# Combining expert results in 512-column products, with three loops written out

**Profile.** How to read it: one execution, slowest core, us unless ns; L and a number is a source line. 1 busy time by engine, 2 the same in 40 slices (tenths; PEclk the granted TensorE clock), 3 DMA queues, 4 the chain that set the end, 5 groups by cost and what they waited for, 6 DMA issues and landing times. The chain is left out here.

```text
span 3059.8 us, 54442 instructions
## 1 busy us (share of the span) xinstructions
PE 2811.3 (92%) x20800; PEld 1996.5 (65%) x20800; DVE 2189.3 (72%) x3071; ACT 1506.6 (49%) x2548; POOL 747.3 (24%) x849
## 2 busy tenths in 40 slices
PE   8969999999999999576999999999999996999998
PEld 4633333333333333255888888888888875999998
DVE  8967777777777775276788888878888863555554
ACT  4532777777777777354223322322222323665564
POOL 4530121212121212264222222222222220111111
PEclk9986999999999999788999999999999998999999
DMA  6775454545454541473334444433344335565653
GB/s 211 265 231 75 87 90 86 91 87 91 86 91 86 92 85 37 132 251 118 78 91 98 113 96 92 91 91 84 91 116 102 91 84 200 200 218 196 214 200 111
DMA packets 350176, 378.63 MB, mean 124 GB/s; under 512 B 19380, under 2 KB 302392, under 8 KB 339512
## 3 DMA queue, kind: packets, MB, share of 16 engines
q1 hardware_dynamic: 350008, 376.38, 48.8%
HBM read 215.62 MB, written 159.91 MB: 123 GB/s over the span
## 5 line engine op out<-in xcount | busy, mean ns | idle before, releaser
L653 DVE TENSOR_REDUCE att_mx<-att_row_ps 128x1 f32<-128x1024 f32 (+7 forms) x768 | 709.9, 954 | 240.9 <-PE att_row_ps L729 228.8
L615 ACT ACTIVATE att_probs<-att_col_ps 128x512 f32<-128x512 f32 (+3 forms) x1536 | 674.1, 492 | 320.1 <-PE att_col_ps L751 307.8
L1267 PE MATMUL disp_ring<-moe_phi,moe_xfT 128*128 (+1 forms) x4096 | 485.0, 277 | 26.1 <-ACT disp_kept L1230 23.5
L1267 PEld LDWEIGHTS disp_ring<-moe_phi,moe_xfT 128*128 128x128 f32 x4096 | 478.4, 193 | 45.1 <-ACT disp_kept L1230 31.1
L726 PE MATMUL att_row_ps<-att_k,att_q 96*128 96x512 bf16 (+3 forms) x1536 | 455.1, 340 | 54.5 <-DMA att_k<-parts 25.5
L1235 ACT ACTIVATE disp_probs<-disp_probs 128x1024 f32<-128x1024 f32 x128 | 135.3, 1057 | 740.0 <-DVE disp_probs L1167 740.0
L1254 POOL TENSOR_TENSOR disp_probs<-disp_probs,disp_inverse 128x1024 f32<-128x1024 f32 x128 | 301.3, 2354 | 790.5 <-DVE disp_inverse L1183 790.5
L1279 PE MATMUL disp_slots_ps<-moe_xf,disp_probs 128*128 128x256 f32 x2048 | 465.0, 380 | 5.6 <-POOL disp_probs L1254 5.6
L751 PE MATMUL att_col_ps<-att_q,att_k 99*128 99x512 bf16 (+3 forms) x1536 | 450.8, 332 | 18.4 <-ACT att_probs L615 18.3
L1279 PEld LDWEIGHTS disp_slots_ps<-moe_xf,disp_probs 128*128 128x128 f32 x2048 | 380.6, 191 | 53.3 <-POOL disp_probs L1254 6.6
L751 PEld LDWEIGHTS att_col_ps<-att_q,att_k 99*128 99x128 bf16 x1536 | 141.8, 97 | 333.2 <-issue 223.4
(11 more groups left out here) (118 smaller groups left out, 3670.6 us busy)
## 6 DMA issues: line engine op xcount, KB each, us to landing
logits<-disp_kept SPq DMA_DIRECT2D x128, 512.0 KB, 5.3
comb_rows<-logits SPq DMA_DIRECT2D x64, 1024.0 KB, 5.1
parts<-qkv_parts SPq DMA_DIRECT2D x64, 384.0 KB, 2.8
att_q<-parts SPq DMA_DIRECT2D x192, 128.0 KB, 5.2
att_k<-parts SPq DMA_DIRECT2D x192, 128.0 KB, 7.6
v_ones<-qkv_v_ones SPq DMA_DIRECT2D x16, 1024.0 KB, 5.5
att_v<-v_ones SPq DMA_DIRECT2D x32, 512.0 KB, 9.9
att_T<-att_o_sb SPq DMA_DIRECT2D x32, 512.0 KB, 3.1
```

The source lines that it names most:

```text
L615: ins = act.activation(probs[i][:, h, 0:width], col_ps[slot][:, 0:width], ACT.Exp, scale=float(HD) ** -0.5)
L653: ins = dve.tensor_reduce(dst, src, AX.X, ALU.max)
L1267: ins = pe.matmul(ring[slot][:, b, :], xfT[:, e, b * S + t * P:b * S + (t + 1) * P], phi_sb[:, e, bass.ds(c * P, P)], start=(e == 0), stop ...
```

**Timings so far.**

| quantity | value |
|---|---:|
| Time, median of 3 (lowest to highest) | 3067.93 us (3065.85 to 3072.39) |
| Profiled execution: its time, its span | 3061.59 us, 3059.8 us |
| PE busy | 2811.3 us, 92% of the span |
| DVE busy | 2189.3 us, 72% |
| ACT busy | 1506.6 us, 49% |
| Combine, 2560 to 3059 us: PE / DVE / ACT busy | 482.65 / 268.23 / 280.39 us |
| Granted TensorE clock in that stretch | 0.98 |
| One quotient on ACT (128x256, L1497) | 474 ns, 64 times |

**Computes.**

```python
x = x + _layernorm(_L0_attn_ref(_layernorm(x), W_packed, b_packed, W_out, b_out))
x = x + _layernorm(_L0_ffn_ref(_layernorm(x), phi, W, b))

def _L0_ffn_ref(x, phi, W, b):
    logits = jnp.einsum('bmd,dnp->bmnp', x, phi)
    dispatch = jax.nn.softmax(logits, axis=0)
    combine = jax.nn.softmax(logits.reshape(bsz, m, n * p), axis=-1).reshape(bsz, m, n, p)
    slots = jnp.einsum('bmd,bmnp->bnpd', x, dispatch)
    y = jnp.einsum('bnpd,nde->bnpe', slots, W) + b[None, :, None, :]
    out = jnp.einsum('bnpd,bmnp->bmd', y, combine)
    return out
```

**Patch.** The high and low parts of y lie side by side in one buffer. The high weights meet both in one 512-column product, and the low weights meet the high part in a 256-column product, so the accumulator has two halves. ScalarE scales the first half as before; VectorE scales the second half and adds it. The loops of projection, dispatch and combine are replaced by straight code with constant indices.

```diff
 def rounds(eng, body, total, per, extra=0):
-    for j in range(per):
-        body(j, j, 0)
-    with eng.Fori(1, total // per - 1) as i:
-        for j in range(per):
-            body(per * i + j, j, i)
+    for u in range(total - per):
+        body(u, u % per, u // per)
...
         def chunk_loop(eng, body, last):
-            body(0, False)
-            with eng.Fori(1, CHUNKS) as c:
-                body(c, True)
+            for c in range(CHUNKS):
+                body(c, c > 0)
             last()
...
-                body(0, False)
-                with pool.Fori(1, CHUNKS) as c:
-                    body(c, True)
+                for c in range(CHUNKS):
+                    body(c, c > 0)
...
-        y_hi = [sb(f"y_hi{i}", [P, CHUNKS, E], F32R) for i in range(2)]
-        y_lo = [sb(f"y_lo{i}", [P, CHUNKS, E], F32R) for i in range(2)]
+        y_both = [sb(f"y_both{i}", [P, CHUNKS, 2, E], F32R) for i in range(2)]
...
         def batches(eng, body):
-            for j in range(2):
-                body(j, j)
-            with eng.Fori(1, B // 2 - 1) as i:
-                for j in range(2):
-                    body(2 * i + j, j)
-            for j in range(2):
-                body(B - 2 + j, j)
+            for b in range(B):
+                body(b, b % 2)
...
                     act.activation(h[s][:, t % NT, :], o_ps[t % 2][:, 0:E], ACT.Copy, scale=inverse[:, t % NROW:t % NROW + 1]
-                                   ).then_inc(h_ready, 1)
+                                   ).then_inc(half_ready, 1)
...
+                def add_low(b, t):
+                    if t < 0:
+                        if isinstance(b, int) and b == 0:
+                            return
+                        b, t = b - 1, t + MT
+                    n = MT * b + t
+                    dve.wait_ge(half_ready, ONE + n + 1)
+                    part = h[t // NT][:, t % NT, :]
+                    dve.scalar_tensor_tensor(out=part, in0=o_ps[t % 2][:, E:2 * E], scalar=inverse[:, t % NROW:t % NROW + 1], in1=part,
+                                             op0=ALU.mult, op1=ALU.add).then_inc(h_ready, 1)
...
                         low(b, t, 0)
                         if t % NT == 1 and before:
                             statistics(u, s)
+                        add_low(b, t - 1)
                         low(b, t, 1)
...
                 batches(dve, body)
+                add_low(B - 1, MT - 1)
                 statistics(UNITS - 1, HALVES - 1)
...
                     for c in range(SIDE):
                         at = s * SIDE + c
-                        for p, q in ((hi, y_hi), (hi, y_lo), (lo, y_hi)):
-                            ins = pe.matmul(o_ps[t % 2][:, 0:E], p[s][:, c, :], q[k][:, at, :],
-                                            start=(at == 0 and p is hi and q is y_hi), stop=(at == CHUNKS - 1 and p is lo))
+                        pe.matmul(o_ps[t % 2][:, :], hi[s][:, c, :], y_both[k][:, at, :, :].rearrange("p i e -> p (i e)"),
+                                  start=(at == 0), stop=(at == CHUNKS - 1), skip_group_check=True)
+                        ins = pe.matmul(o_ps[t % 2][:, 0:E], lo[s][:, c, :], y_both[k][:, at, 0, :],
+                                        start=False, stop=(at == CHUNKS - 1), skip_group_check=True)
                     ins.then_inc(used, 1)
```

More of the change, by code:

```diff
@@ L1379, in combine @@
         x1_ready, o_stored = sems("x1_ready", HALVES), sems("o_stored", HALVES)
-        h_ready = sem("h_ready")
+        half_ready, h_ready = sem("half_ready"), sem("h_ready")
         ve_ready, rstd_ready, hn_ready, out_ready = sem("ve_ready"), sem("rstd_ready"), sem("hn_ready"), sem("out_ready")
@@ L1535, in split_y @@
                         dve.wait_ge(used, ONE + SIDES * MT * (b - 1))
-                    part = lambda a: a[k][:, g * GROUP:(g + 1) * GROUP, :]
-                    dve.tensor_copy(part(y_hi), y_raw[g % 2][:, :, :]).then_inc(y_hi_ready, 1)
+                    part = lambda i: y_both[k][:, g * GROUP:(g + 1) * GROUP, i, :]
+                    dve.tensor_copy(part(0), y_raw[g % 2][:, :, :]).then_inc(y_hi_ready, 1)
                     dve.wait_ge(y_hi_ready, ONE + r + 1)
-                    dve.tensor_tensor(part(y_lo), y_raw[g % 2][:, :, :], part(y_hi).bitcast(F32), ALU.subtract).then_inc(y_split, 1)
+                    dve.tensor_tensor(part(1), y_raw[g % 2][:, :, :], part(0).bitcast(F32), ALU.subtract).then_inc(y_split, 1)
+                def add_low(b, t):
[8 more added lines that the diff above has]
+                                             op0=ALU.mult, op1=ALU.add).then_inc(h_ready, 1)
                 def invert(b, t):
```

**Effect.** The kernel now needs 0.69% less time.

The changed kernel takes 3047.38 us (median of 6 runs, 3043.07 to 3049.35) against 3067.93 us for the kernel before beside it: 20.6 us less, ratio 0.9931 with an interval of 0.9917 to 0.9945. The forecast was 3045 us, within 3030 to 3059.

The account below looks back on a forecast made before the run. The prediction took TensorE as the limit where the change acts, in the combine. Its terms, 17 + 6.7 - 0.5, gave about 23 us less, so 3045 us, range 3030 to 3059.

Parts of the forecast that it names:

- fewer products: Combine on TensorE: three 256-column products become one of 512 and one of 256, group 0.36 to 0.34 us, gain 17 us.
- the combine's jump back: Combine loop's one jump back: 6.7 us lost, part idle, part at the halved clock; written out, this goes.
- 0.5 us lost behind the last tile: Combine, VectorE: one more addition per tile fits into idle time except behind the last tile, adding 0.5 us.
- its 13 to 20 us: Combine products: gain if the excess over streaming belongs to each product; nothing if it grows with the columns.
- The second addition on VectorE: Combine: one addition per tile, about as long as the 474 ns quotient, in idle time except behind the last tile.
- The dispatch and the projection: Written-out loops there: almost nothing expected, TensorE being busy 65.8 of 67.5 us a dispatch chunk and filling the projection.
- The way to a slower kernel: Straight dispatch waits for its instructions, 6.7 us in each of 14 chunks, about 3139 us; given little chance.

**Why the prediction was right.**

The forecast was 23 us less, by 17 us from fewer products, 6.7 us from the combine's jump back and 0.5 us lost behind the last tile. The measured change is 20.6 us less, 3047.38 us, with an interval of 16.9 to 25.5 us; beside another set of runs of the kernel before it was 18.3 us. The stages of the two traces account for 18.4 us: 18.9 us in the combine, less 0.5 behind its last product. So the mechanism held, but that the first median came within 2.4 us of the forecast is partly luck: by the traces the forecast was about 5 us too high, all of it in the term for the products.

**The main cause is the 512-column products, and they alone are enough.** With all three loops kept and only the products changed, the kernel takes 3049.01 us, against 3048.95 for the full change and 3067.23 for the kernel before, on the same chip. The combine, which TensorE fills, shrinks from 487.0 us to 468.6 with them alone and to 468.3 with the full change in those runs. Two effects make this up:

- **Fewer products: 12.0 us, where 17 was forecast; this is the term that was mis-sized.** A tile went from 7.494 to 7.307 us, times 64. The columns are the same, 768 to a block, and at the 1.2 GHz clock a block takes 0.64 us either way. At 2.4 GHz a block of three products took 0.360 us and one of two takes 0.348, both above the 0.320 us of the columns alone. So a product costs about 13 ns beyond its columns (0.040 us over three, 0.028 over two), and taking one out of each of 1,024 blocks saved 12 ns each. The forecast had taken 0.22 and 0.12 us from a timeline of the attention, with 2-byte operands and rounded to 0.01 us; the difference of 0.02 us between blocks carried an error nearly as large as the 0.012 us that came out. The combine's own figure was at hand: 0.120 us for 256 columns, which stream in 0.107, leaves 13 ns a product, or 13 to 14 us. The forecast had that as the low end of its 13 to 20 us.
- **The stop at the jump: 6.7 us, right in size.** TensorE stood idle for 4.6 us at the one jump back in the combine, and then ran 24 products in 4.96 us instead of 2.88 at the halved clock. With only TensorE's part of that loop written out, the kernel before takes 6.6 us less; with all three loops written out, 6.3 us less. It was TensorE's own jump, and nothing else in the loops that could be told from zero.

**What the forecast did not see is that the new products remove the stop too.** It gave the 6.7 us to the writing out. But with the loop kept and a third of the products gone, the stop is gone as well, because the looped code is shorter: 16 tiles have 1,536 records of products and weight loads instead of 2,048. The queue that brings instructions shows it: with its loop the kernel before moved 35 packets in the combine, as many as straight code (33), so the looped code was fetched a second time; with the new products it moved 19 with the loop and 24 straight, so it was not. Either part removes the stop; together they remove it once. That is why the parts alone, 6.3 us for the loops and 18.2 us for the products, sum to 24.5 us, while the whole gave 18.3 beside the same runs as the products alone: the difference of 6.2 us is the stop of about 6.7 us, counted twice.

**The second addition on VectorE was rightly put off the path.** It takes 483 ns a tile, in a stage where VectorE is busy for 296 of 481 us, and no product waits for it. Behind the last tile it adds 0.5 us, as forecast (11.6 to 12.1 us from the last product's start to the end).

**The dispatch and the projection were rightly given almost nothing.** From its first product to the combine the dispatch took 1132.2 us with its loop and 1132.8 written out. One chunk's code is held, and no instruction packet was moved in 13 of its passes, so its jumps were free. The projection took 180.8 to 181.4 us written out and 181.6 to 182.7 looped, about 1 us less. The way to a slower kernel that the forecast named, 6.7 us lost in each of 14 chunks by a straight dispatch that waits for its instructions, did not come: straight code is brought in time (54 packets in those 13 chunks) without an idle time put down to it. What did make the dispatch wait was a longer loop: with two chunks to a pass all 6 jumps stopped TensorE, by 1.1 us on average, and the kernel became 9.8 us longer.

It stays open why a jump back over 2,048 records stops TensorE for 4.6 us in the combine and one over about 2,112 for 1.1 us in the dispatch; no run here varied what else differs between them.

The Trainium skill, page "TensorE: Matmul & The Clock Gate", section "Wait — 56ns, not 53.3ns?", tells of a fixed cost for each product that is hidden at the lower clock and shows at the higher one. The traces agree in kind (0.64 us a block for two or three products at 1.2 GHz, 0.348 and 0.360 at 2.4 GHz), but not in size: the page has about 2.5 ns, here it is about 13 ns for 4-byte operands whose weights are loaded anew for each product. No run parted the weight load from the product.

**What to carry to other kernels.**

When TensorE fills a stage, count its products as well as their columns: here each cost about 13 ns beyond its columns at full clock, so meeting two right sides with one set of weights in 512 columns paid, even with a second accumulator half and one more addition on an engine with idle time. Read the fixed cost from many products in a row (24 in 2.88 us), not from the difference of two starts rounded to 0.01 us. A loop on TensorE jumped back for nothing here while its code was held (1,056 and 1,536 records of products and weight loads), and stopped when it was longer (2,048 and 2,112). Shorten the looped code or write it out, but don't expect both to pay. Before changing either, compare the instruction queue's packets in the loop's stretch with those of straight code: 19 against 24 meant a loop that was held, 35 against 33 one that was not.

**What was not expected.**

- The jump's price did not grow with the length of the loop. With about 1,056 and 1,536 records of products and loads in the loop it was zero; with 2,048 and about 2,112 TensorE stopped, once for 4.6 us and six times for 1.1 us on average.
- A stop of 4.6 us cost 6.7, since TensorE's clock was at its lower level behind it. Behind the stops of 0.8 to 1.7 us in the dispatch it stayed at 1.00.
- The start of the dispatch moved by up to 9 us between executions (1428.3 to 1437.5 us), most of it in the attention and its closing, which are unchanged code. A stage's own length is the firmer measure: the combine's products took 480.2 and 480.4 us in two kernels with their loop written out for TensorE, and 468.1 to 468.6 us in four executions with 512-column products.
